# Moving the feed-forward chain into the attention of a pipelined vision-transformer layer, and the turn of the normalised rows one stage ahead

**Profile.** The page is one execution under the profiler, slowest core; times in us unless marked ns, Lnnn a source line. Parts: engine busy times, 40 slices in busy tenths (PEclk is TensorE's granted clock), DMA queues, the critical chain, the costliest instruction groups (busy, mean ns, idle before and its releaser), DMA issues.

```text
span 1794.3 us, 48133 instructions
## 1 busy us (share of the span) xinstructions
PE 1625.1 (91%) x15648; PEld 1471.3 (82%) x15648; DVE 1473.4 (82%) x3174; ACT 1016.9 (57%) x2109; POOL 599.6 (33%) x647
## 2 busy tenths in 40 slices
PE   6667999999999999999999999999999999999874
PEld 6656888888888888888888888888888888888764
DVE  4556888889988888899888888998888889988843
ACT  0243666556656665566566655665666556656441
POOL 1132343334323433343234333432343334322220
PEclk9878999999999999999999999999999999999887
DMA  5234345444444454444444545444345444443411
GB/s 204 95 100 133 106 145 152 146 144 126 125 139 112 139 149 145 143 129 123 140 111 138 150 146 148 126 121 141 103 144 150 146 143 126 126 118 104 118 34 36
DMA packets 130894, 229.79 MB, mean 128 GB/s; under 512 B 34878, under 2 KB 113312, under 8 KB 119840
## 3 DMA queue, kind: packets, MB, share of 16 engines
q1 hardware_dynamic: 130848, 229.18, 43.1%
HBM read 149.22 MB, written 65.03 MB: 119 GB/s over the span
## 4 chain that ended last, share of the span: by engine, by line
PE 49%; issue 15%; DVE 13%; DMA 9%; ACT 5%; POOL 3%; SPq 2%; DVEq 1%; ACTq 0%; POOLq 0%
PE dense L542 11%; PE dense L756 6%; DMA g<-shares 5%; PE value_bank L706 3%; DVE g_hi L1193 3%; DVE g_lo L1196 3%; PE score L638 2%; PE dense L725 2%; PE score L605 2%; PE far L725 2%; PE far L638 2%; PE score L634 2%; SPq L419 2%; PE far L670 2%; DMA shares<-sums 2%
## 5 line engine op out<-in xcount | busy, mean ns | idle before, releaser
L1315 POOL TENSOR_SCALAR_AFFINE_SELECT e_far<-e_far 128x512 f32<-128x512 f32 x256 | 169.0, 660 | 524.1 <-ACT e_far L936 524.0
L936 ACT ACTIVATE e_far<-far 128x392 f32<-128x392 f32 x352 | 166.3, 501 | 123.1 <-PE far L670 123.0
L1307 POOL TENSOR_TENSOR x_lo<-x_raw,x_hi 128x1176 fp32r<-128x1176 f32 x62 | 165.8, 2695 | 203.1 <-ACT x_hi L871 203.1
L1112 DVE TENSOR_REDUCE negmax<-score 98x2 f32<-98x392 f32 (+1 forms) x384 | 199.0, 551 | 18.6 <-PE score L638 18.6
L1300 POOL TENSOR_TENSOR rstd<-shifted,minus_half 98x4 f32<-98x4 f32 x64 | 75.0, 1172 | 416.6 <-DVE shifted L1064 416.6
L1112 DVE TENSOR_REDUCE negmax<-far 98x2 f32<-98x392 f32 (+1 forms) x384 | 203.2, 556 | 5.7 <-PE far L638 0.4
L1321 POOL TENSOR_SCALAR_AFFINE_SELECT e_near<-e_near 68x272 f32<-68x272 f32 x256 | 201.1, 785 | 0.0
L756 PE MATMUL dense<-g_hi,sign 128*128 128x392 f32 x512 | 195.0, 381 | 0.2
L542 PE MATMUL dense<-x_hi,tok_hi 128*128 128x392 f32 x384 | 141.0, 367 | 42.6 <-DVE h L1202 32.8
L756 PE MATMUL dense<-g_lo,sign 128*128 128x392 f32 x512 | 173.6, 339 | 0.0
L946 ACT ACTIVATE xn<-dense,b,alpha 128x392 f32<-128x392 f32 x64 | 43.4, 678 | 186.4 <-PE dense L756 186.4
(11 more groups left out here) (173 smaller groups left out, 4962.7 us busy)
## 6 DMA issues: line engine op xcount, KB each, us to landing
x_raw<-x_in SPq DMA_DIRECT2D x32, 1176.0 KB, 6.0
parts_kept<-part SPq DMA_DIRECT2D x192, 196.0 KB, 2.9
q_stack<-parts_kept SPq DMA_DIRECT2D x192, 196.0 KB, 3.6
k_stack<-parts_kept SPq DMA_DIRECT2D x192, 196.0 KB, 3.4
h_kept<-h_new SPq DMA_DIRECT2D x32, 392.0 KB
g<-o_sums SPq DMA_DIRECT2D x256, 49.0 KB, 2.2
g<-shares SPq DMA_DIRECT2D x128, 98.0 KB
h_now<-h_kept SPq DMA_DIRECT2D x32, 392.0 KB
```

The costliest lines, as they stand in the source:

```text
L936: act.activation(e_far[:, i % E_SLOTS, 2 * pair:2 * pair + 2, :].rearrange("k h q -> k (h q)"), far_banks[(2 * i + pair) % 3][:, 0:2 * T], ...
L1112: dve.tensor_reduce(negmax[:, heads, 2 * image + qt], max_banks[f % 4][0:Q, 0:count * keys].rearrange("q (h k) -> q h k", h=count), AX.X, ...
L1307: pool.tensor_tensor(x_lo[:, at, :], x_raw[:, at, :], seen(x_hi[:, at, :]), ALU.subtract).then_inc(x_lo_done.sem, 1)
L1315: pool.affine_select(out=tile, in_=tile, compare_op=ALU.is_ge, fill=0.0, base=0, pattern=[[0, 4], [1, P]], channel_multiplier=-1).then_inc ...
```

**Starting point.**

| | before |
|---|---|
| time, median of 3 runs | 1794.56 us |
| the profiled execution's own time | 1796.01 us |
| its span | 1794.3 us |
| PE busy | 1625.1 us, 91% |
| DVE busy | 1473.4 us, 82% |
| ACT busy | 1016.9 us, 57% |
| POOL busy | 599.6 us, 33% |
| mean granted TensorE clock | 0.973 |

**Reference program.**

```python
h = patches(x) @ W                                    # 64 x 196 x 256
n = layernorm(h)
q, k = n @ Wqk (folded), half of each head rotated     # 16 heads of 16
v = n @ Wv (folded)
h = h + softmax(causal(q @ k.T / 4)) @ v @ Wc
n = layernorm(h)
h = h + gelu(n @ bin(w1).T + b1) @ bin(w2).T + b2      # bin: sign times mean absolute value, 256 -> 1024 -> 256
```

**Modification.**

- The output projection of chunk c-1 goes from the last attention step to steps 1 and 2. On DVE the residual and the statistics come ahead of the split of q, the normalisation ahead of the split of k. On POOL the power (the reciprocal root) goes between the masks of step 4 and step 5.
- The tokens are computed one stage earlier (c+3), all of them after `ffn_up`; none stay before or inside the attention.
- `turn_front`, the transposes of the normalised rows for q, k and v, leaves the fills of the maxima and stands between the two halves of the token product, a stage ahead (chunk c+2). The split of its result leaves DVE's maxima and stands after the split of the gelus.
- The final sum is written into `xn1` and not into `h1`, and it is stored from there.
- Banks are dealt anew, and waits with them. The prologue computes one more chunk of tokens and one more turn.

```diff
-    out_banks, v_banks = [dense[1], far[1]], [score[1], near]
-    turn_banks = [[near, value_bank], [value_bank, score[0]]]
+    out_banks, v_banks = dense, [score[0], near]
+    turn_banks = [[score[0], near], dense]
-    up_banks = [far[0], far[1], dense[0], dense[1]]
+    up_banks = [far[0], far[1], score[1], value_bank]
...
 # PE, body
                     scores(c, f, front)
...
-                    if front and f == TURN_AT:
-                        pe.wait_ge(v_ready.sem, v_ready.all(c))
-                        turn_front(n)
...
-            if tok:
-                tokens(m, 0)
-                tokens(m, 1)
             if attend:
                 for i in range(G):
                     if i >= E_SLOTS:
                         weigh(c, i - E_SLOTS, front)
                     scores_t(c, i)
-                    if tok and i == 2:
-                        tokens(m, 2)
                     scores_t_near(c, i, front)
-                    if ffn and i == G - 1:
-                        project_out(b, 0, attend, front)
-                        project_out(b, 1, attend, front)
+                    if ffn and i in (1, 2):
+                        project_out(b, i - 1)
                 for i in range(G - E_SLOTS, G):
                     weigh(c, i, front)
...
+            if ffn:
+                turn_ffn(b)
+            if front:
+                for image in range(PER):
+                    project_v(n, image, 0)
+                    project_v(n, image, 1)
+            if ffn:
+                for k in range(KH):
+                    ffn_up(b, k, attend)
+            if tok:
+                for piece in range(3):
+                    tokens(m, piece)
+            if norm:
+                turn_front(c + 2)
             if tok:
                 for piece in range(3, 6):
                     tokens(m, piece)
-            if front:
-                project_v(n, 0, 0)
-            if ffn:
-                turn_ffn(b, attend)
-            if front:
-                project_v(n, 0, 1)
-            if tok:
                 turn_tokens(m)
-            if ffn:
-                for k in range(KH):
-                    ffn_up(b, k, tok)
-            if front:
-                project_v(n, 1, 0)
-                project_v(n, 1, 1)
...
 # DVE, body
-                    if front and f == TURN_AT + 3:
-                        split_turned(0, n)
...
-            if front:
-                rotate(n, 0)
-                split_qk(n, 0)
-                middle_part(n, 0)
-                last_part(n, 0)
-                rotate(n, 1)
-                split_qk(n, 1)
             if ffn:
                 residual(b)
                 stats_of(1, h1, range(TILES))
                 moments_of(1, b)
             if front:
-                middle_part(n, 1)
+                rotate(n, 0)
+                split_qk(n, 0)
+            if front:
+                middle_part(n, 0)
+                last_part(n, 0)
             if ffn:
                 normalise(b)
+                split_turned(1, b)
+            if norm:
+                dve.wait_ge(h_ready.sem, h_ready.all(c + 2))
+                stats_of(0, h_new, range(TILES))
+                moments_of(0, c + 2)
             if front:
+                rotate(n, 1)
+                split_qk(n, 1)
+            if norm:
+                shift_front(c + 2)
+            if front:
+                middle_part(n, 1)
                 last_part(n, 1)
             if ffn:
-                split_turned(1, b)
-            if tok:
-                dve.wait_ge(h_ready.sem, h_ready.all(m))
-                stats_of(0, h_new, range(TILES))
-                moments_of(0, m)
-            if ffn:
-                split_g(b, 0)
-            if tok:
-                shift_front(m)
-            if ffn:
-                for pair in range(2, KH, 2):
+                for pair in range(0, KH, 2):
                     split_g(b, pair)
+            if norm:
+                split_turned(0, c + 2)
...
 # POOL, body
             if attend:
                 for i in range(G):
                     mask(c, i)
-            if ffn:
-                power(1, b)
-            if tok:
-                power(0, m)
+                    if ffn and i == POWER_AT:      # POWER_AT = 4
+                        power(1, c - 1)
...
+            if norm:
+                power(0, c + 2)
```

More of the change, by code:

```diff
@@ L42 @@
 DOWN_AT = [3 + 5 * i // 2 for i in range(8)]
-TURN_AT, TOKENS_AT = 11, 22
+POWER_AT = 4
 E_SLOTS = 3
@@ L482, in store, with body @@
             sp.wait_ge(out_ready.sem, value)
-            sp.dma_start(dst.rearrange("t p d -> p t d"), h1[:, :, :]).then_inc(out_stored.sem, 16)
-        def body(c, attend=True, front=True, tok=True, prefetch=True, ffn=True, late=True):
+            sp.dma_start(dst.rearrange("t p d -> p t d"), xn[1][:, :, :]).then_inc(out_stored.sem, 16)
+        def body(c, attend=True, front=True, norm=True, tok=True, prefetch=True, ffn=True, late=True):
             if ffn:
+                load_h(c - 1)
                 spread_shares(c - 1)
@@ L489, in body @@
                 load_guard(c)
-            if prefetch:
-                load_x(c + 3, c + 2)
-            if ffn:
-                load_h(c - 1)
-            if front:
-                store_h(c + 1)
             if late:
                 store(c - 2)
+            if prefetch:
+                load_x(c + 4, c + 3)
+            if norm:
+                store_h(c + 2)
             if front:
@@ L503, in _ @@
         load_x(1, 0)
+        store_h(0)
         load_x(2, 1)
         load_stack(0, -1)
-        store_h(0)
+        store_h(1)
+        load_x(3, 2)
         body(0, ffn=False, late=False)
@@ L509, in _ @@
         body(2)
-        with sp.Fori(3, CHUNKS - 3) as c:
+        with sp.Fori(3, CHUNKS - 4) as c:
             body(c)
[L512 to L516, removed]
+        body(CHUNKS - 4, prefetch=False)
+        body(CHUNKS - 3, prefetch=False, tok=False)
+        body(CHUNKS - 2, prefetch=False, tok=False, norm=False)
+        body(CHUNKS - 1, prefetch=False, tok=False, norm=False, front=False)
+        body(CHUNKS, prefetch=False, tok=False, norm=False, front=False, attend=False)
+        body(CHUNKS + 1, prefetch=False, tok=False, norm=False, front=False, attend=False, ffn=False)
         sp.wait_ge(out_stored.sem, out_stored.all(CHUNKS - 1))
@@ L529, in tokens @@
                 if there(n - 4):
-                    pe.wait_ge(out_ready.sem, out_ready.count(n - 4, 1))
+                    pe.wait_ge(xn_lo_done[1].sem, xn_lo_done[1].all(n - 4))
                 elif there(n - 1):
[L532 to L538, removed]
+                    pe.wait_ge(h_ready.sem, h_ready.all(n - 1))
             steps = [(k, a, b) for k in range(KF) for a, b in ((x_hi, w["tok_hi"]), (x_lo, w["tok_hi"]), (x_hi, w["tok_lo"]))]
@@ L571, in turn_front @@
             for k in range(KD):
+                if there(n - 1):
+                    pe.wait_ge(v_ready.sem, v_ready.count(n - 1, 2 * k + 2))
                 for t in range(TILES):
@@ L597, in project_v @@
                 if image == 0:
-                    pe.wait_ge(exp_far.sem, exp_far.all(n - 1))
+                    pe.wait_ge(o_ready.sem, o_ready.all(n - 1))
                 else:
@@ L608, in project_v, with scores @@
                 mm.then_inc(v_mm_done.sem, 1)
-        def scores(c, f):
+        def scores(c, f, front):
             image, r = divmod(f, 12)
@@ L618, in scores @@
                     pe.wait_ge(exp_far.sem, exp_far.all(c - 1))
[L619 to L623, removed]
+                pe.wait_ge(v_ready.sem, v_ready.all(c))
+                if front:
+                    pe.wait_ge(xn_lo_done[0].sem, xn_lo_done[0].count(c + 1, 1))
+            if f == 1 and there(c - 2):
+                pe.wait_ge(gelu_done.sem, gelu_done.count(c - 2, 7))
             if f >= 4:
@@ L645, in turn_max @@
             value1 = known(pe, o_ready.all(c - 1)) if there(c - 1) else 0
+            value3 = known(pe, gelu_done.all(c - 2)) if there(c - 2) else 0
             value2 = known(pe, xn_lo_done[0].all(c + 1)) if front else 0
@@ L653, in turn_max @@
                 pe.wait_ge(o_ready.sem, value1)
+            if there(c - 2):
+                pe.wait_ge(gelu_done.sem, value3)
             pe.transpose(value_bank[0:HEADS * TILES, 0:Q], negmax[:, :, :].rearrange("q h t -> q (h t)"),
@@ L711, in weigh, with project_out @@
             mm.then_inc(pv_done.sem, 1)
[L713 to L718, removed]
+        def project_out(b, u):
+            if there(b - 1):
+                pe.wait_ge(out_ready.sem, out_ready.count(b - 1, u + 1))
+            else:
+                pe.wait_ge(h_ready.sem, h_ready.count(b + 3, u + 1))
             if u == 0:
@@ L727, in project_out, with ffn_up @@
             mm.then_inc(proj_done.sem, 1)
[L729 to L734, removed]
+        def ffn_up(b, m, attend):
             if m == 0:
@@ L738, in ffn_up @@
                 pe.wait_ge(xn_lo_done[1].sem, xn_lo_done[1].all(b))
```

(142 more changed lines are left out.)

18 lines of the change are left out of this document (7 added, 11 removed).

**After the run.** New time over old: 1.0478, so slower.

The changed kernel takes 1883.52 us (median of 4 runs, 1872.66 to 1888.12) against 1794.74 us before: a ratio of 1.0478, 95% interval 1.0419 to 1.0536. It is slower by 4.8%.

The account below looks back on a forecast made before the run. PE was taken to bound the kernel, busy 48.9 of 51.7 us a stage. About 1 us won over 28 full stages, less the prologue's cost: 1794.6 - 28 + 6, about 1773 us, range 1748 to 1801.

Parts of the forecast that it names:

- last token turn: Last token turn of a stage: it waits for ACT's copy, which adds 0.5 us of PE idleness.
- the tokens' wait for a bank: After the q/k projections, PE's wait of about 1.5 us for a bank that DVE's final sum frees goes away.
- The step that failed in the sum: the attention: Attention lasts about 14.2 us: masks 11.0, power 1.17, about 1.3 before and 0.8 after; about 1 us PE idleness appears.
- PE's work left in the attention: About 13.2 us, from 15.8 us less tokens of 2.4 us before it and about 1.1 us inside.
- What could be won: PE's idle time in a mid-run stage, at most some 2.8 us, of which about 1 us is won net.
- less work in the maxima: The fills of the maxima lose one turn on PE and its split on DVE; they used to wait about 1 us.
- the feared late chain of residual, statistics, power and normalisation: At the feed-forward turn: closing 2 us late makes the stage 52.7 us, about 1828 us; half that, 1800; slower 0.19.
- prologue and end together: The prologue's additional tokens and turn have little beside them and give back about 6 us.

**Why the prediction was wrong.**

- The main cause: the change took the output projection, 2.9 us of TensorE (PE) work, away from the end of the attention, where it stood beside GpSimd's last masks, while the chain of those masks grew from 11.0 to 13.85 us. PE idles there for 1.75, 0.27 and 0.37 us. That costs twice, in idle time and in clock, about half each of the 2.93 us by which a stage grew (51.15 to 54.08 us).
- The first half is idle time at full clock. In two stages of the changed kernel the clock never fell; they took 52.67 and 52.68 us, 1.5 us more than before. In the attention of one of them PE idled for 3.0 us, against 0.9 us before. The last token turn (PE's transposes of the new tokens) added a wait of 0.6 us, and the tokens' wait for a bank gave back 1.2 us, which makes the 1.5 us.
- The second half is TensorE's clock, for which the forecast had no term. The granted clock falls from 1.00 (2.4 GHz) to 0.50 (1.2 GHz) in 25 of some 27 stages, a drop behind each gap; before, in none. The weighing, the feed-forward turn and the value projection that follow run slow, the last for 4.54 us and not 2.84 us. One minus the clock, summed over 1530 us, rose from 6.8 to 64.8 us, up to 2.05 us a stage; the stages without a drop show that about 1.4 us of it counted (1.7 us over 26 stages in the middle, where the means are 51.25 and 54.40 us).
- The proof is the run with ten needless matmuls in that gap: the masks were as late as ever, PE had more to do, and the time fell from 1883.5 to 1835.2 us, from 1.0478 to 1.0255 of the kernel before, with one drop left. Its stages took 52.7 us. So the gap makes the clock fall, and the 2.6% that remain are not clock.
- The Trainium skill, "TensorE: Matmul & The Clock Gate", Part 1, says that a gate passes half or all of the clock's pulses, depending on how busy PE has been. The trace agrees, with 0.50 and 1.00 as its levels.
- The step that failed in the sum: the attention. I forecast that it would last 14.2 us, with masks in a steady chain of 11.0 us and a power (the reciprocal root) of 1.17 us among them, and that about 1 us of PE idleness would appear. It took 16.5 us, at either clock, and 2.1 us of idleness appeared. The masks with the power took 13.85 us and not 12.2 us: GpSimd waits for exponentials for 0.91 and 1.28 us, which it did not do before, and the power took 1.80 us, while the masks by themselves became shorter (9.9 against 11.0 us). The waits are probably the early projection's, which stands ahead of the next scores on PE: with the projection in quarters on four steps they came as 0.43, 0.92 and 0.91 us. Lengths on that engine do not add up: taking the power out shortened the chain by 0.5 us only, since the masks by themselves then took 11.2 us, and putting one into the kernel before lengthened it by 0.83 us. What stretches them stays open.
- A slip in the sum: PE's work left in the attention was put at 13.2 us, but the numbers that it was worked out from give 12.3 us (15.8 - 2.4 - 1.1), and with that 1.9 us of idleness and not 1. The trace shows 13.5 us of PE work at full clock, so the figure was about right and the subtraction was not.
- What could be won was put too high: all of PE's 2.8 us of idle time in the stage read, of which 1.5 us for the tokens' wait for the bank that the final sum frees and about 1 us for the maxima. That wait did go away, but it was 1.2 us on average (29.7 us in 25 waits between 300 and 1600 us), and PE waited for the maxima only 3.6 us in 22 waits. The rest, short waits inside the attention, stayed.
- Right: the last token turn waits 0.58 us for ScalarE's copy; I had said 0.5 us. So idleness was exchanged and not won: PE's waits are 3.2 us a stage against 2.1 us.
- Right in part: I counted on less work in the maxima. VectorE lost the split there, but its maxima take 13.6 us in both kernels (922.75 to 936.37 us, 1017.41 to 1031.02 us), now with 154 us of waiting for PE's scores in the whole run, against 19 us. That stretch is bound by PE, and the turn taken out of it is paid elsewhere.
- Not what happened: the feared late chain of residual, statistics, power and normalisation. PE does not wait for it in the changed kernel. It did once the projection was spread over four steps, in a run without the power among the masks: 1.53 us in the stage read, 26 drops, 1900.9 us.
- Wrong in sign: prologue and end together became 7.4 us shorter; I had charged 6 us. Here the clock helped: with more work in the prologue, it was 0.90 and not 0.79 on average between 38 and 120 us, worth up to 9 us.

Is the power among the masks to blame? Not by itself: the kernel before with such a power, but its projection still at the end of the attention, took 1.0024 of its own time. That power took 1.00 us, though, and not 1.80 us. Without the power the changed kernel took 1842.1 us, and most of those 41 us were clock, since the gap had become several shorter ones and 10 drops were left. With half of the value projection moved into the gap it took 1809.1 us, 1.0093 of the kernel before. So the gap is the fault. That it comes from moving the cover away, and not only from the later masks, fits all of these runs, but no run put the projection back at the end of the changed kernel's attention.

**What to carry to other kernels.**

Before moving work away from a place, ask what waits it covers there: here 2.9 us of projection stood beside the last masks, and without it PE idled. Where PE bounds the kernel, price a new gap by its length and by what it does to the granted clock (here about half of the loss each); look at the clock in 1 us windows behind every gap. If gaps can't be closed, move real work into the longest, and test the idea first with needless matmuls.

**What the runs showed of the hardware.**

- Gaps of 1.75, 0.27 and 0.37 us in an otherwise busy PE brought the clock to 0.50 in 25 of some 27 stages; in one of the others gaps of 1.75, 0.27 and 0.41 us left it at 1.00. Gaps of up to 1.1 us (without the power) did it in 10 stages, and one gap of 1.0 to 1.1 us a stage (value projection moved) in 3.
- A kernel became 48 us faster (by the ratios some 40 us) by ten additional matmuls a stage.
- The same GpSimd instructions vary with what runs beside them: a power among the masks took 1.00 to 1.10 us in the kernel before, and 1.80 us in the changed one; a mask of 128x512 took 0.63 to 1.37 us within one attention. Taking 1.80 us out of that chain shortened it by 0.5 us.
